# Tokenizer stage: rows folded into even and odd halves before the Fourier transform, 7 hidden groups of 116, no set-up block

### Which function is being tuned?

```python
xp = x.reshape(B, C, S, P)                      # patches of 200 samples
fr = jnp.fft.rfft(xp, axis=-1)                  # 101 frequencies
feats = jnp.concatenate([jnp.abs(fr), jnp.angle(fr)], axis=-1)
h = jax.nn.gelu(feats @ w1 + b1, approximate=False)   # 202 -> 808
out = h @ w2 + b2                                     # 808 -> 128
```

### What was edited?

The set-up block is gone. All loads start inside the tokenizer block, rows of step 0 first, and each large matrix goes in two transfers, of 96 (or 112) partitions and of the rest. VectorE folds each patch of 200 samples, ahead of the transposes, into sums x[n] + x[200-n] (101 values) and differences (99 values), which the cosine and the sine part need alone; a spectrum is then two matmuls instead of four. The 808 hidden units are padded to 812 = 7 x 116. The loop over steps is unrolled, the spectrum of step i+1 comes behind hidden group 0, the transposes of step i+2 behind the last group, and VectorE stores step i-1 between the two halves of the work on the angle.

```diff
-NHID = 8
+NHID, HT = 7, 116
...
-def setup(nc, t, a, ctx):
-
-    s = Sems(nc, ctx, "setup", "loaded matrices")
-    t.setup_sems = s
-    loads = [(t.ident, a["c_ident"]), (t.dft, a["c_dft"]), (t.b1, a["tok_b1"]), (t.b2, a["tok_b2"])]
-    with nc.Block() as block:
-
-        @block.sync
-        def _(sp):
-            for dst, src in loads:
-                sp.dma_start(dst[tuple(slice(None) for _ in dst.shape)], src).then_inc(s["loaded"], 16)
-            sp.wait_ge(s["loaded"], 16 * len(loads))
-
-        @block.vector
-        def _(dve):
-            dve.wait_ge(s["loaded"], 16 * len(loads))
-            dve.tensor_copy(t.ident16[:, :], t.ident[:, :])
-
-        @block.scalar
-        def _(act):
-            act.wait_ge(s["loaded"], 16 * len(loads))
-            act.dma_start(t.w1[:, :, :], a["tok_w1"]).then_inc(s["matrices"], 16)
-            act.dma_start(t.w2[:, :, :], a["tok_w2"]).then_inc(s["matrices"], 16)
...
-        s = Sems(nc, ctx, "tok", "w1_doubled padded loaded0 loaded1 tr xt dft squares sum mag ratio atan feat "
-                                 "hid_ps hid out_ps stored")
-        rows = [sb(f"rows{i}", [P, 2 * NPATCH * HP]) for i in range(2)]
...
+
+        s = Sems(nc, ctx, "tok", "ident dft biases w1 w2 w1_doubled padded loaded0 loaded1 folded tr xt spectrum squares "
+                                 "sum mag ratio atan feat hid_ps hid out_ps stored")
+        w1, w2 = sb("w1", [NF, 2, NHID * HT]), sb("w2", [HT, NHID, D])
...
+                def load(i):
                     if there(i - 2):
-                        sp.wait_ge(s["tr"], i - 1)
-                    sp.dma_start(rows[p][:, 0:T], x_rows[bass.ds(i * P, P), :]).then_inc(s[f"loaded{p}"], 16)
-
-                each_step(sp, lambda: sp.wait_ge(s["padded"], 2), load, lambda: None)
+                        sp.wait_ge(s["folded"], i - 1)
+                    sp.dma_start(rows[i % 2][:, :, :].rearrange("p s n -> p (s n)")[:, 0:T],
+                                 x_rows[i * P:(i + 1) * P, :]).then_inc(s[f"loaded{i % 2}"], 16)
+
+                load(0)
+                sp.dma_start(t.ident[:, :], a["c_ident"]).then_inc(s["ident"], 16)
+                for f0, f1 in ((0, 96), (96, NF)):
+                    sp.dma_start(dft[f0:f1, :, :], a["c_dft"][f0:f1]).then_inc(s["dft"], 16)
+                load(1)
+                sp.dma_start(b1[:, :], a["tok_b1"]).then_inc(s["biases"], 16)
+                sp.dma_start(b2[:, :], a["tok_b2"]).then_inc(s["biases"], 16)
+                for i in range(2, STEPS):
+                    load(i)
 
...
-                def turn(i, k, p):
-
-                    pe.wait_ge(s[f"loaded{p}"], k * 16 + 16)
-                    for j in range(2 * NPATCH):
-                        mm = pe.transpose(PS[0:HP, j % 2, (j // 2) * P:(j // 2 + 1) * P],
-                                          rows[p][:, j * HP:(j + 1) * HP], t.ident[:, :])
+                def turn(i):
+                    p = i % 2
+                    pe.wait_ge(s["folded"], i + 1)
+                    if there(i - 1):
+                        pe.wait_ge(s["xt"], i)
+                    for part in range(2):
+                        for j in range(NPATCH):
+                            mm = pe.transpose(PS[0:SIZE[part], part, j * P:(j + 1) * P],
+                                              fold[p][:, part, j, 0:SIZE[part]], t.ident[:, :])
                     mm.then_inc(s["tr"], 1)
 
-                def spectrum(i, p):
+                def spectrum(i):
                     pe.wait_ge(s["xt"], i + 1)
                     if there(i - 1):
                         pe.wait_ge(s["feat"], i)
                     for part in range(2):
-                        for half in range(2):
-                            mm = pe.matmul(PS[0:NF, 2 + part, :], t.dft[:, half, part, :],
-                                           xt[p][:, half].rearrange("h q s -> h (q s)"),
-                                           start=(half == 0), stop=(half == 1))
-                    mm.then_inc(s["dft"], 1)
-
-                def up(i, p, m):
+                        n = SIZE[part]
+                        mm = pe.matmul(PS[0:NF, 2 + part, :], dft[0:n, part, :],
+                                       xt[i % 2][0:n, part].rearrange("h q s -> h (q s)"), start=True, stop=True)
+                    mm.then_inc(s["spectrum"], 1)
+
+                def up(i, m):
                     if m == 0:
                         pe.wait_ge(s["feat"], i + 1)
                     if m >= 2 or there(i - 1):
                         pe.wait_ge(s["hid"], i * NHID + m - 1)
+                    bank = 4 + (i * NHID + m) % 2
                     for f in range(2):
-                        mm = pe.matmul(PS[0:NF, 4 + m % 2, :], t.w1[:, f, m * NF:(m + 1) * NF],
-                                       feat[p][:, f, :], start=(f == 0), stop=(f == 1))
+                        mm = pe.matmul(PS[0:HT, bank, :], w1[:, f, m * HT:(m + 1) * HT],
+                                       feat[i % 2][:, f, :], start=(f == 0), stop=(f == 1))
                     mm.then_inc(s["hid_ps"], 1)
...
-                def start():
-                    turn(0, 0, 0)
-                    spectrum(0, 0)
-                    pe.wait_ge(s["w1_doubled"], 1)
-
-                def body(i, k, p):
+                pe.wait_ge(s["ident"], 16)
+                turn(0)
+                pe.wait_ge(s["dft"], 32)
+                spectrum(0)
+                turn(1)
+                pe.wait_ge(s["w1_doubled"], 1)
+                for i in range(STEPS):
+                    up(i, 0)
                     if there(i + 1):
-                        turn(i + 1, k + p, 1 - p)
-                    for m in range(NHID):
-                        up(i, p, m)
-                        if m == 1:
-                            if there(i + 1):
-                                spectrum(i + 1, 1 - p)
-                            if there(i - 1):
-                                down(i - 1, 1 - p)
-
-                each_step(pe, start, body, lambda: down(STEPS - 1, 1))
+                        spectrum(i + 1)
+                    up(i, 1)
+                    if there(i - 1):
+                        if i == 1:
+                            pe.wait_ge(s["w2"], 32)
+                        down(i - 1)
+                    for m in range(2, NHID):
+                        up(i, m)
+                    if there(i + 2):
+                        turn(i + 2)
+                down(STEPS - 1)
 
...
+                for f0, f1 in ((0, 96), (96, NF)):
+                    act.dma_start(w1[f0:f1, :, :], a["tok_w1"][f0:f1]).then_inc(s["w1"], 16)
+                for f0, f1 in ((0, 112), (112, HT)):
+                    act.dma_start(w2[f0:f1, :, :], a["tok_w2"][f0:f1]).then_inc(s["w2"], 16)
+                magnitude(0)
+                angle(0)
+                act.wait_ge(s["biases"], 32)
+                for i in range(STEPS):
                     for m in range(NHID):
                         act.wait_ge(s["hid_ps"], i * NHID + m + 1)
-                        act.activation(hid[p][:, m], PS[0:NF, 4 + m % 2, :], ACT.Gelu,
-                                       bias=t.b1[:, m:m + 1]).then_inc(s["hid"], 1)
-                        if m == 1 and there(i + 1):
-                            magnitude(i + 1, 1 - p)
+                        if m == 0 and there(i - 2):
+                            act.wait_ge(s["out_ps"], i - 1)
+                        act.activation(hid[i % 2][:, m], PS[0:HT, 4 + (i * NHID + m) % 2, :], ACT.Gelu,
+                                       bias=b1[:, m:m + 1]).then_inc(s["hid"], 1)
+                        if m == 0 and there(i + 1):
+                            magnitude(i + 1)
                         if m == 3 and there(i + 1):
-                            angle(i + 1, 1 - p)
-
-                each_step(act, start, body, lambda: None)
+                            angle(i + 1)
...
+                def fold_rows(i):
+
+                    p, k = i % 2, i // 2
+                    dve.wait_ge(s[f"loaded{p}"], k * 16 + 16)
+                    if there(i - 2):
+                        dve.wait_ge(s["tr"], i - 1)
+                    x, back = rows[p][:, :, 1:HP], rows[p][:, :, PATCH - 1:HP:-1]
+                    dve.tensor_copy(fold[p][:, 0, :, 0:NF:HP], rows[p][:, :, 0:NF:HP])
+                    dve.tensor_tensor(fold[p][:, 0, :, 1:HP], x, back, ALU.add)
+                    dve.tensor_tensor(fold[p][:, 1, :, 0:HP - 1], x, back, ALU.subtract)
+                    dve.drain()
+                    dve.nop().then_inc(s["folded"], 1)
+
+                def columns(i):
+                    p = i % 2
                     dve.wait_ge(s["tr"], i + 1)
-                    for half in range(2):
-                        c = dve.tensor_copy(xt[p][:, half].rearrange("h q s -> h s q"),
-                                            PS[0:HP, half, :].rearrange("h (s q) -> h s q", s=NPATCH))
+                    if there(i - 2):
```

(207 more changed lines are left out.)

### What does the profiler show before the change?

How to read it: one execution, slowest core, us unless ns; L and a number is a source line. 1 busy time by engine, 2 the same in 40 slices (tenths; PEclk the granted TensorE clock), 3 DMA queues, 4 the chain that set the end, 5 groups by cost and what they waited for, 6 DMA issues and landing times. The chain is left out here.

```text
span 2403.6 us, 36040 instructions
## 1 busy us (share of the span) xinstructions
PE 1561.1 (65%) x11817; PEld 1165.1 (48%) x11850; DVE 1349.9 (56%) x3174; ACT 809.0 (34%) x1436; POOL 476.2 (20%) x476
## 2 busy tenths in 40 slices
PE   2999469996078846945885342368846999972072
PEld 1555357775056525843652230357744777752041
DVE  2444444553457734764774787476664666667710
ACT  1555135453046631213663230122213555430020
POOL 0000022220200001742000230047740000000075
PEclk8999779998579975977998556579987999985586
DMA  1000022221432230132320000301130000013054
GB/s 48 14 13 0 17 50 63 65 68 38 67 81 75 61 110 26 52 70 66 77 72 10 0 0 0 120 26 52 53 100 11 1 0 0 1 64 106 5 113 75
DMA packets 164292, 112.40 MB, mean 47 GB/s; under 512 B 19245, under 2 KB 156660, under 8 KB 163262
## 3 DMA queue, kind: packets, MB, share of 16 engines
q1 hardware_dynamic: 145682, 77.20, 12.4%
q0 software_dynamic: 13328, 20.99, 3.9%
q10 hardware_dynamic: 5148, 12.50, 1.6%
HBM read 48.63 MB, written 25.95 MB: 31 GB/s over the span
## 5 line engine op out<-in xcount | busy, mean ns | idle before, releaser
L2311 ACT ACTIVATE bil_pr<-psum,bil_nm 128x256 f32<-128x256 f32 x256 | 107.5, 471 | 133.0 <-DVE bil_nm L2339 133.0
L2339 DVE TENSOR_REDUCE bil_nm<-psum 128x2 f32<-128x512 f32 x128 | 88.2, 689 | 96.7 <-PE psum L2217 96.4
L2217 PE MATMUL psum<-bil_ut,bil_tq 128*128 128x256 f32 x512 | 134.3, 386 | 0.0
L2659 POOL DMA_INDIRECT ec_xg<-ec_tokens,ec_idx_u x32 | 31.5, 985 | 507.6 <-DVE ec_idx_u L2638 498.1
L233 PE MATMUL psum<-tok_feat,w 101*101 101x512 f32 x256 | 119.4, 617 | 10.1 <-ACT tok_hid L287 9.9
L1254 DVE TENSOR_REDUCE l0mha_nm<-psum 128x2 f32<-128x512 f32 x128 | 87.2, 689 | 43.2 <-PE psum L1015 42.7
L1254 DVE TENSOR_REDUCE l1mha_nm<-psum 128x2 f32<-128x512 f32 x128 | 87.1, 688 | 43.3 <-PE psum L1015 42.8
L798 DVE TENSOR_REDUCE win_nm<-psum 120x8 f32<-120x960 f32 x64 | 72.8, 1159 | 66.3 <-PE psum L526 64.7
L719 POOL TENSOR_TENSOR win_parts<-win_qk,win_zero 128x512 bf16<-128x512 f32 x16 | 16.6, 1038 | 463.6 <-ACT win_qk L652 463.6
L2217 PEld LDWEIGHTS psum<-bil_ut,bil_tq 128*128 128x128 f32 x512 | 92.8, 192 | 17.1 <-issue 6.9
L1141 ACT ACTIVATE l0mha_pt<-psum 128x512 f32<-128x512 f32 x128 | 76.4, 601 | 64.5 <-PE psum L1027 64.5
(11 more groups left out here) (657 smaller groups left out, 4213.1 us busy)
## 6 DMA issues: line engine op xcount, KB each, us to landing
win_qs<-win_parts SPq DMA_DIRECT2D x96, 64.0 KB, 2.5
win_ks<-win_parts SPq DMA_DIRECT2D x96, 64.0 KB, 2.6
l0mha_qs<-l0mha_parts SPq DMA_DIRECT2D x96, 64.0 KB, 2.7
l0mha_ks<-l0mha_parts SPq DMA_DIRECT2D x96, 64.0 KB, 2.6
l1mha_qs<-l1mha_parts SPq DMA_DIRECT2D x96, 64.0 KB, 2.7
l1mha_ks<-l1mha_parts SPq DMA_DIRECT2D x96, 64.0 KB, 2.6
l2moe_got<-l2moe_out SPq DMA_DIRECT2D x8, 512.0 KB, 7.4
ec_wd<-in_ec_down SPq DMA_DIRECT2D x16, 256.0 KB
```

Of the source, the lines that this page charges most:

```text
L2217: mm = pe.matmul(PS[:, h % 4, q * L:(q + 1) * L], tq[p][:, h, q * P:(q + 1) * P], ut[p][:, :], start=True, stop=True)
L2311: i = act.activation(pr[h % 4][:, q, :], PS[:, h % 4, q * L:(q + 1) * L], ACT.Exp, bias=nm[:, h, q:q + 1])
L2339: dve.tensor_reduce(nm[:, h, :], PS[:, h % 4, :].rearrange("q (j c) -> q j c", j=2), AX.X, ALU.max, negate=True).then_inc(s["mx"], 1)
```

### How fast was the old version?

| | us |
|---|---|
| time, median of 3 (lowest to highest) | 2400.58 (2397.29 to 2401.72) |
| profiled execution: its own time / span | 2405.7 / 2403.6 |
| TensorE busy over the span | 1561.1 (65%) |
| VectorE / ScalarE busy over the span | 1349.9 (56%) / 809.0 (34%) |
| loads of the weight matrices issued by ScalarE | from 4.55 |
| first load of rows issued by SyncE | 12.00 |
| TensorE busy, 100 to 250 of the span, by 50 | 47.43, 47.43, 47.43 |
| granted clock there (share of 2.4 GHz) | 1.00, 1.00, 1.00 |
| granted clock, 20 to 60 and 60 to 100 | 0.70, 0.91 |
| VectorE / ScalarE busy, 100 to 250 | 64.15 / 71.77 |
| DMA rate while only the weight matrices were loading (28 to 49) | 26 GB/s |
| TensorE's waits in 60 to 262 | 9.9 for Gelu in 7 waits, 0.8 once ahead of a down projection |

### What happened to the run time?

Run time went down by 2.3%.

The changed kernel takes 2347.23 us (2344.23 to 2351.55, 4 runs) against 2401.15 for the kernel before on the same chip; the ratio is 0.977, 95% interval 0.9754 to 0.9786. The profiled execution fell from a span of 2403.6 to 2349.7, which is 53.9 less. The tokenizer alone ends 52.9 earlier; all that follows it takes 2135.5 before and 2134.5 after.

The account below looks back on a forecast made before the run. TensorE was taken to bound the tokenizer once it runs, behind a start that waits for loads. 24 + 35.6 - 3.5 = 56 us saved, 54 with a little lost in later clock, gave 2346 us, between 2333 and 2364.

Parts of the forecast that it names:

- the start with 24: Tokenizer start: rows issued first and weights in divisible pieces bring the first hidden group near 29.5, 24 us saved.
- the loop with 32.1: Tokenizer loop: 35.6 us less TensorE work, less 3.5 given back to waits for the copied transposed rows.
- The chain that gave 29.5: Tokenizer start: load 7.4, fold about 2, transposes to arctangent 19, angle 2.3, so first hidden group near 29.5.
- TensorE bounds the loop: Tokenizer loop: TensorE is the bounding engine, busy 47.43 of every 50 us, so its dropped work counts in full.
- the full time of the dropped hidden group: TensorE in the loop: 32 hidden records dropped save 14.9 us, 64 down records dropped save 7.3.
- the wait for the copied columns: TensorE in the loop: copied transposed rows come just after the spectrum wants them, about 0.5 us in 7 steps, 3.5.
- The term that was mis-sized: the spectra: TensorE's spectra: half of their 30.7 us goes, 13.4 of it behind the first step.
- TensorE's waits for Gelu: TensorE in the loop: its waits for Gelu behind the arctangent, 9.9 us before, stay.
- VectorE's slack: VectorE in the tokenizer: half its time is free, so the folds fit into it.
- The other side: Granted clock at half for two and a half steps, or in later stages, gives back 54 us: about 2401; slower 0.02.
- little lost in later clock: Stages behind the tokenizer: unchanged, but a little lost in clock takes the total gain from 56 to 54 us.

### Why was the prediction right, and where its terms were off?

**The outcome.** 2346 us was forecast, between 2333 and 2364; 2347.23 was measured. Of the 53.9 us by which the span fell, 24.2 come from the start of the tokenizer (first hidden group at 29.41 instead of 53.61) and 28.7 from its loop (185.8 instead of 214.5 us); 1.0 lies in the stages behind. So the time fell because rows and weights come earlier, and because TensorE, which bounds the loop, has less to do in it: the period of a step went from 26.72 to 23.01 us. Both parts were forecast, the start with 24 and the loop with 32.1.

**The start, right in size, too simple in cause.** The prediction said that the rows would come 11 us earlier and that the weights, sent in divisible pieces, would no longer hold up VectorE. The trace shows both: transposes at 9.04 instead of 19.35, and the wait of 12.41 us for the weights gone. The chain that gave 29.5 for the first hidden group does not add up as written: load 7.4, fold 2, transposes to arctangent 19 and angle 2.3 are 30.7, or 31.45 with the issue at 0.75. Measured were 6.99, 1.30, 17.49 and 2.88 (the doubling of the weights included), which with 0.75 give the 29.41; the third term fell by the spectrum of two matmuls (3.70 instead of 5.50), which the chain left out. That 29.5 was met so closely is luck.

What the prediction did not see is that in the kernel before the rows were late for the same reason as the weights. The two transfers of the weights, 101 partitions each, ran at 26 GB/s with a DMA share of 0.06, one sixteenth; ScalarE was held 6.12 us in issuing the second of them, the set-up block could not end, and the rows were issued at 12.00. With the weights in pieces and nothing else changed, the kernel before issued its rows at 7.01 and reached the first hidden group at 35.31: 18.3 of the 24.2 us; its median time was 2387.38 us, against 2403.95 for the kernel before measured beside it. The ways overlap, though. With each matrix in one transfer again, the changed kernel loses only 7.35 us of its start, and with VectorE waiting for both matrices 4.5 more; the other 12.35 are left, by subtraction, for the early issue without a set-up block and for a second matrix of 116 partitions, which no run undid one by one. How the time of the start splits among block, order and pieces thus depends on which is undone first.

The page "DMA: Bandwidth & Descriptors" of the Trainium skill, in its section "Why a DMA increments its semaphore by 16 and not by 1", says that a transfer is spread over the largest number of engines, up to 16, that divides its slowest dimension on both sides. By that rule 101 partitions go over 1 engine, 116 over 4 and 96 or 112 over 16, and the trace agrees: a share of 0.06 for 101, and 4.5 us from the first to the second matrix of 116 partitions, at first still at a share of 0.06, where a quarter of it, left over on the engine that carried the first, would need 4.0 at 26 GB/s and the whole of it 16 (estimates from the sizes).

**TensorE bounds the loop: right.** The prediction took the full time of the dropped hidden group as won: 14.9 us of hidden matmuls and 7.3 of down projections. The trace after shows 14.2 and 7.2 less of them, and with eight groups of 101 put back the loop grew by 20.6 us and the time to 2370.82. With the fold taken out (a spectrum is four matmuls again), the loop grew by 10.3 us, the period of a step from 23.01 to 24.73, which is the difference of the two spectra (3.68 and 1.96) to the hundredth. Taken singly they are worth 30.9 in the loop, where 28.7 was won; the difference of 2.2 matches the wait for the copied columns that the new order adds, 2.1.

**The term that was mis-sized: the spectra.** The prediction took half of all the time of the spectra, less 2 for the first step, 13.4 us. But the first spectrum, which lies before the loop, took 5.50 us, where those in the loop took 3.60: its first records stood 0.85 us apart, those of the loop 0.43. The seven in the loop went from 25.2 to 14.5, a gain of 10.7. Seven times 3.60 - 1.88 would have been 12.0; 0.8 went since the second spectrum now comes while the granted clock is still 0.50 (2.69 us), and 0.5 since six of them stand behind a wait and take 1.96. That is 2.7 of the 3.4 us by which the loop fell short: 0.8 and 0.5 as said, and 1.4 because half of a mean over all eight spectra had been taken. A group's busy time over its count mixes both levels; a term for a stretch has to be taken from the instructions of that stretch.

The profile's column for the granted clock reads 1.00 over the 5.50 us of that first spectrum all the same. It also reads 1.00 while TensorE was idle from 20 to 41 us in the changed kernel with whole matrices and VectorE waiting for both, and the four records behind took 3.73 us, twice the 1.88 of the loop. So early in these traces the spacing of the records is the surer guide.

**Waits.** TensorE's waits for Gelu were forecast to stay at 9.9 us and were 11.2. Its wait for the copied columns, new with this order, was to cost 3.5 and shows as 2.1 (0.35 in each of six steps). Hidden groups, down projections and spectra less the two waits, 14.2 + 7.2 + 10.7 - 2.1 - 1.3 = 28.7, closes the account of the loop. Both waits are gaps in TensorE's own order: with the transposes moved ahead of the last hidden group, where TensorE waits 1.29 us for Gelu anyway, the period fell to 21.53 and the kernel took 2336.28 us, a ratio to the kernel before of 0.9718 against the change's 0.977.

**VectorE's slack: right.** The folds were to fit into VectorE's idle time. They cost it 0.17 + 0.56 + 0.56 us a step, and taking them out left both waits of the repeating step, 1.29 and 0.35, as they were.

**The other side did not come.** The way to no gain at all was a granted clock of half for two and a half steps. It was 1.00 from 60 to 210 us, with TensorE busy 46.3 to 46.7 of each 50 us. Ahead of that, besides the first records of the loop, both kernels have one short stretch at 0.50, behind the first wait of 2.17 us for Gelu: from 42 to 44 us after, where 12 hidden records took 7.10 us instead of about 5.3, and from 70 to 74 before, where 16 took 10.30 instead of 7.03. The "little lost in later clock" of 2 us was not lost either: the stages behind took 2134.5 instead of 2135.5. In the six variants they took 2127.9 to 2136.0, so they wander by 8 us on their own, and no part of the result is to be sought there. The nearness of 2346 to 2347.23 is partly luck: the loop's shortfall of 3.4 and the stages behind, 3 better than assumed, cancelled. On the granted clock, the page "TensorE: Matmul & The Clock Gate" of the Trainium skill says that the gate follows how busy the engine has recently been; the trace agrees so far as it goes, with 1.00 in the densely filled loop and 0.72 from 14 to 30 us in the changed kernel, where TensorE was busy for 4.71 us. The 1.00 read over 21 idle us, told above, would speak against it, but the records behind them ran at half pace.

### What carries over to other kernels?

Look at the partition count of every large load and at the DMA share while it runs: a share of one sixteenth beside idle engines is a transfer that went over one engine, and it delays the issues behind it on its queue and the end of a block as well as its own reader. Where one engine bounds a loop, price a change by the instructions of that loop at that loop's clock, then look in the new order for each operand that the bounding engine has just produced itself, and put independent work into the gap where it already waits. Undo the parts of a change one by one before crediting any: parts that cure the same wait do not add.

### What did the runs show of the hardware that was not expected?

ScalarE's second load took 6.12 us to issue behind a transfer of 101 partitions (7.71 and 8.04 in the two runs of the changed kernel with whole matrices), and 0.35 to 0.5 us a piece behind divisible ones. VectorE's sum with one operand read backwards, 128x396 in float32, took 0.56 us, 1.41 ns an element of a partition, close to the 1.35 of its forward sums of 101x512 in 0.69. Matmuls with 116 columns of weights took the same 0.43 us a record, start to start, as those with 101.
